# First block's LoRA chain by single tiles and ahead of the second block, second weight unit read in round 6, last keys turned for three tiles

### What does this kernel compute?

```python
h = take(W, ids) + SCALING * (take(lora_A, ids) @ lora_B)        # rank 16
xn = layernorm(h)
# lightning attention: 16 heads of 128, a scan with a decayed state
q, k, v = split(silu(xn @ w_qkv))
scores = (q @ k.T) * decay ; state = block_decay * state + (k * k_decay).T @ v
o = scores @ v + (q * q_decay) @ state
o = norm_w * o * rsqrt(mean(o * o) + eps)
h = h + (sigmoid(xn @ w_gate) * o) @ w_out
xn = layernorm(h)
h = h + (silu(xn @ w_gate2) * (xn @ w_up)) @ w_down              # hidden 2048
```

### What was edited?

The first block's low-rank rows are cast, reduced, turned, multiplied and added one tile at a time; the four tiles have banks TK, O, Y and A. The second block's rows go through bank KV instead of C. ScalarE makes 4 instead of 6 decay tables ahead of the chain and its first two weight casts behind it, and normalises the first block ahead of copying the second block's turned rows. VectorE clears a_parts in GpSimd's place, does the first block's factors ahead of the weight splits, and of the second block's four additions three behind the first block's low parts; the raw copies are a function of their own, placed later. The low rows of block 3 come ahead of the factors of block 2, and the weight splits of round 2 ahead of the last raw copies. Every block is turned tile by tile. The second weight unit is read in round 6 and no longer behind the last V store. The second half's keys are turned and scaled for three tiles and not four.

```diff
@@ -274,7 +274,7 @@
...
                 sp.dma_start(b_raw[row:row + RANK, :], lora_b).then_inc(b_in, DMA)
-            sp.dma_start(slope[:, :], slopes.broadcast_to([P, HEADS])).then_inc(consts_in, DMA)
+            sp.dma_start(slope[:, :], slopes.broadcast_to([P, HEADS])).then_inc(slope_in, DMA)
             for x in range(KC):
@@ -328,13 +328,13 @@
...
                     sp.dma_start(ow_raw[:, :], wo[0]).then_inc(ow_loaded, DMA)
+                if r == 6:
+                    load_unit(1, weights_of(1, 0))
             for c in range(BT):
...
             sp.wait_ge(tab_stored, DMA)
-            load_unit(1, weights_of(1, 0))
             def load_table(c):
@@ -440,7 +440,6 @@
...
             nc.gpsimd.memset(b_raw, 0.0).then_inc(b_zeroed, 1)
-            nc.gpsimd.memset(a_parts[:, :, :].bitcast(F32), 0.0).then_inc(a_zeroed, 1)
             nc.gpsimd.iota(exponent_i[:, 0:P], pattern=[[-1, P]], base=0, channel_multiplier=1
@@ -677,18 +676,25 @@
...
             def lora_high(n):
+                tiles, at = slice(BT * START[n], BT * (START[n] + 1)), slice(BT * (n % 2), BT * (n % 2 + 1))
                 for c in range(BT):
                     act.wait_ge(gathered[BT * n + c], DMA)
-                act.wait_ge(a_zeroed, 1)
-                tiles, at = slice(BT * START[n], BT * (START[n] + 1)), slice(BT * (n % 2), BT * (n % 2 + 1))
                 for col in (0, 32):
...
+            def first_lora_rows(c):
+                act.wait_ge(gathered[c], DMA)
+                act.wait_ge(a_zeroed, 1)
+                for col in (0, 32):
+                    nc.scalar.copy(a_parts[:, BT * START[0] + c, col:col + RANK], a_tok[:, c, :]).then_inc(a_hi_done, 1)
+                act.wait_ge(a_turned, c + 1)
+                nc.scalar.copy(tile(aT, c), C[0:PARTS, c * P:(c + 1) * P]).then_inc(aT_ready, 1)
             def keep_lora_rows(n):
-                act.wait_ge(a_turned, n + 1)
-                if n:
-                    act.wait_ge(delta_done, BT * n)
-                nc.scalar.copy(aT[:, :], C[0:PARTS, :]).then_inc(aT_ready, 1)
+                act.wait_ge(a_turned, BT + n)
+                act.wait_ge(delta_done, BT * n)
+                nc.scalar.copy(aT[:, :], (KV if n == 1 else C)[0:PARTS, :]).then_inc(aT_ready, 1)
@@ -746,21 +752,21 @@
...
             nc.scalar.copy(loraB[:, :], b_raw).then_inc(b_hi_done, 1)
+            act.wait_ge(exponents, 4)
+            act.wait_ge(slope_in, DMA)
+            for h in range(4):
+                decay_table(h)
+            for c in range(BT):
+                first_lora_rows(c)
             for x in (0, 1):
                 split_v(x, 0)
-            act.wait_ge(exponents, 4)
-            act.wait_ge(consts_in, 2 * DMA)
-            for h in range(6):
-                decay_table(h)
-            lora_high(0)
-            keep_lora_rows(0)
-            for h in range(6, HEADS):
+            for h in range(4, HEADS):
                 decay_table(h)
...
             lora_high(1)
+            normalise(0)
             keep_lora_rows(1)
-            normalise(0)
             xn_high(0)
@@ -792,6 +798,7 @@
...
+            act.wait_ge(consts_in, DMA)
             for m in range(2 * GROUPS):
@@ -822,7 +829,8 @@
...
                 act.wait_ge(k_turned, 2 * c.s + beta + 1)
-                nc.scalar.activation(k_tok[:, beta, :], (TK, A)[beta][:, :], ACT.Copy, scale=decay_k
+                cols = slice(0, (SCANS - BT if beta else BT) * P)
+                nc.scalar.activation(k_tok[:, beta, cols], (TK, A)[beta][:, cols], ACT.Copy, scale=decay_k
                                      ).then_inc(k_tok_done, 1)
@@ -1006,10 +1014,16 @@
...
                 tiles, at = slice(BT * START[n], BT * (START[n] + 1)), slice(BT * (n % 2), BT * (n % 2 + 1))
-                dve.wait_ge(a_hi_done, 2 * n + 1)
+                dve.wait_ge(a_hi_done, 2 * BT + 2 * n - 1)
                 nc.vector.tensor_tensor(a_parts[:, tiles, 64:64 + RANK], a_tok[:, at, :],
...
                                         ).then_inc(a_parts_done, 1)
+            def first_lora_low(c):
+                at = BT * START[0] + c
+                dve.wait_ge(a_hi_done, 2 * c + 1)
+                nc.vector.tensor_tensor(a_parts[:, at, 64:64 + RANK], a_tok[:, c, :],
+                                        a_parts[:, at, 0:RANK].bitcast(F32), ALU.subtract).then_inc(a_parts_done, 1)
@@ -1097,6 +1111,9 @@
...
                                             ).then_inc(xn_lo_done, 1)
+            def keep_raw(n):
+                half, beta = START[n] // 2, START[n] % 2
                 if n == 2:
@@ -1135,39 +1152,49 @@
...
+            nc.vector.memset(a_parts[:, :, :].bitcast(F32), 0.0).then_inc(a_zeroed, 1)
             dve.wait_ge(exponents, 3)
...
                                     ).then_inc(b_ready, 1)
+            first_lora_low(0)
+            for c in range(BT):
+                if c + 1 < BT:
+                    first_lora_low(c + 1)
+                add_deltas(0, (TK, O, Y, A), (c,))
+                statistics_early(0, (c,))
+            scale_and_shift(0)
             for x in (0, 1):
                 split_v(x, 0)
-            lora_low(0)
-            for c in range(BT):
-                add_deltas(0, turn_banks, (c,))
-                statistics_early(0, (c,))
             lora_low(1)
-            scale_and_shift(0)
             for x in (2, 3):
                 split_v(x, 0)
-            add_deltas(1, v_banks)
+            add_deltas(1, v_banks, (0,))
             xn_low(0)
+            add_deltas(1, v_banks, range(1, BT))
+            keep_raw(0)
             statistics_early(1)
...
             xn_low(1)
+            keep_raw(1)
             lora_low(2)
...
                 split_v(x, 1)
+            lora_low(3)
             scale_and_shift(2)
-            lora_low(3)
             add_deltas(3, turn_banks)
             xn_low(2)
+            keep_raw(2)
             statistics_early(3)
...
             xn_low(3)
-            for r in range(2, GROUPS + 1):
+            for x in range(KC):
+                split_v(x, 2)
+            keep_raw(3)
+            for r in range(3, GROUPS + 1):
                 for x in range(KC):
@@ -1405,11 +1432,23 @@
...
         def _(pe):
+            def first_lora_rows(c):
+                pe.wait_ge(a_parts_done, c + 1)
+                pe.wait_ge(a_hi_done, 2 * (c + 1))
+                nc.tensor.transpose(C[0:PARTS, c * P:(c + 1) * P], a_parts[:, BT * START[0] + c, :].bitcast(F32),
+                                    ident[:, :]).then_inc(a_turned, 1)
+            def first_delta(c):
+                pe.wait_ge(aT_ready, c + 1)
+                pe.wait_ge(b_ready, 1)
+                nc.tensor.matmul((TK, O, Y, A)[c][:, :], tile(aT, c), loraB[:, :], start=True, stop=True
+                                 ).then_inc(delta_done, 1)
             def turn_lora_rows(n):
-                pe.wait_ge(a_parts_done, n + 1)
-                pe.wait_ge(a_hi_done, 2 * (n + 1))
+                pe.wait_ge(a_parts_done, BT + n)
+                pe.wait_ge(a_hi_done, 2 * (BT + n))
                 for c in range(BT):
-                    last = nc.tensor.transpose(C[0:PARTS, c * P:(c + 1) * P],
+                    last = nc.tensor.transpose((KV if n == 1 else C)[0:PARTS, c * P:(c + 1) * P],
                                                a_parts[:, BT * START[n] + c, :].bitcast(F32), ident[:, :])
@@ -1418,31 +1457,23 @@
...
-            def turn_xn(n, by_tile=False):
-                if by_tile:
-                    for c in range(BT):
-                        pe.wait_ge(xn_ready, BT * n + c + 1)
-                        for kc in range(KC):
-                            turned = nc.tensor.transpose(tile(turn_banks[kc], c), tile(xn_tok[:, c, :], kc), ident[:, :])
-                            if c == BT - 1:
-                                turned.then_inc(xn_turned, 1)
-                    return
-                pe.wait_ge(xn_ready, BT * (n + 1))
-                for kc in range(KC):
-                    for c in range(BT):
-                        last = nc.tensor.transpose(tile(turn_banks[kc], c), tile(xn_tok[:, c, :], kc), ident[:, :])
-                    last.then_inc(xn_turned, 1)
+            def turn_xn(n):
+                for c in range(BT):
+                    pe.wait_ge(xn_ready, BT * n + c + 1)
+                    for kc in range(KC):
+                        turned = nc.tensor.transpose(tile(turn_banks[kc], c), tile(xn_tok[:, c, :], kc), ident[:, :])
+                        if c == BT - 1:
+                            turned.then_inc(xn_turned, 1)
             pe.wait_ge(const_step, 3)
-            turn_lora_rows(0)
-            pe.wait_ge(aT_ready, 1)
-            pe.wait_ge(b_ready, 1)
-            deltas(turn_banks)
+            for c in range(BT):
+                first_lora_rows(c)
+                first_delta(c)
             pe.wait_ge(h_ready, BT)
             turn_lora_rows(1)
-            pe.wait_ge(aT_ready, 2)
+            turn_xn(0)
```

(14 more changed lines are left out.)

### Where does the old version spend its time?

The page is one execution under the profiler, slowest core; times in us unless marked ns, Lnnn a source line. Parts: engine busy times, 40 slices in busy tenths (PEclk is TensorE's granted clock), DMA queues, the critical chain, the costliest instruction groups (busy, mean ns, idle before and its releaser), DMA issues.

```text
span 1645.2 us, 25036 instructions
## 1 busy us (share of the span) xinstructions
PE 1591.5 (97%) x8032; PEld 1338.9 (81%) x8032; DVE 1085.2 (66%) x1718; ACT 732.2 (45%) x1240; POOL 985.7 (60%) x1000
## 2 busy tenths in 40 slices
PE   4999989999999999999999999999999998999998
PEld 3778778888888888888888888888778886888886
DVE  5623115666666666755677666677998788877786
ACT  5444335444444446444546544463434434333332
POOL 4100117667656766876777667678786668566651
PEclk9999999999999999999999999999999999999999
DMA  6544532222122212131223122113221111411111
GB/s 206 176 141 142 167 106 65 62 64 67 57 61 63 68 57 61 48 123 61 77 68 94 52 64 68 59 62 122 65 96 52 56 48 39 154 57 49 53 51 64
DMA packets 97389, 133.41 MB, mean 81 GB/s; under 512 B 6128, under 2 KB 45040, under 8 KB 97312
## 3 DMA queue, kind: packets, MB, share of 16 engines
q1 hardware_dynamic: 96032, 128.10, 25.0%
q0 software_dynamic: 1280, 4.33, 0.8%
HBM read 100.93 MB, written 31.47 MB: 80 GB/s over the span
## 4 chain that ended last, share of the span: by engine, by line
PE 89%; DVE 6%; issue 2%; POOL 1%; ACT 1%; DMA 1%; POOLq 0%; SPq 0%; ACTq 0%; DVEq 0%
PE bank_b L1402 7%; PE bank_b L1404 7%; PE bank_b L1403 7%; PE bank_a L1402 5%; PE bank_a L1404 5%; PE bank_a L1403 5%; PE bank_c L1402 4%; PE bank_c L1404 4%; PE bank_c L1403 4%; PE bank_st L1549 3%; PE bank_st L1403 2%; PE bank_st L1402 2%; PE bank_st L1404 2%; PE bank_kv L1402 2%; PE bank_kv L1403 2%; PE bank_kv L1404 2%
## 5 line engine op out<-in xcount | busy, mean ns | idle before, releaser
L464 POOL TENSOR_TENSOR w_lo<-wsum,w_hi 128x512 fp32r<-128x512 f32 x160 | 214.5, 1341 | 107.5 <-ACT w_hi L715 63.6
L470 POOL TENSOR_TENSOR wsum<-wraw 128x256 f32<-128x256 f32 x80 | 62.2, 777 | 340.5 <-DMA wraw<-attn_w 285.5
L464 POOL TENSOR_TENSOR w_lo<-wraw,w_hi 128x512 fp32r<-128x512 f32 (+1 forms) x160 | 162.8, 1027 | 57.4 <-ACT w_hi L720 34.1
L1402 PE MATMUL bank_b<-xs_hi,w_hi 128*128 128x512 f32 x480 | 189.0, 394 | 7.6 <-DVE u L1190 6.4
L1404 PE MATMUL bank_b<-xs_hi,w_lo 128*128 128x512 f32 x480 | 188.6, 393 | 0.0
L1403 PE MATMUL bank_b<-xs_lo,w_hi 128*128 128x512 f32 x480 | 188.0, 392 | 0.0
L819 ACT CAST o_hi<-o 128x512 fp32r<-128x512 f32 x128 | 79.0, 617 | 146.6 <-DVE o L1328 105.5
L1402 PE MATMUL bank_a<-xs_hi,w_hi 128*128 128x512 f32 x320 | 129.4, 404 | 4.6 <-ACT u L741 4.6
L464 POOL TENSOR_TENSOR ow_lo<-ow_raw,ow_hi 128x512 fp32r<-128x512 f32 x64 | 89.4, 1397 | 68.3 <-ACT ow_hi L736 68.3
L715 ACT CAST w_hi<-wsum 128x512 fp32r<-128x512 f32 x80 | 49.9, 624 | 172.8 <-PE bank_c L1404 87.4
L1404 PE MATMUL bank_a<-xs_hi,w_lo 128*128 128x512 f32 x320 | 125.5, 392 | 0.0
(11 more groups left out here) (277 smaller groups left out, 4336.0 us busy)
## 6 DMA issues: line engine op xcount, KB each, us to landing
wraw<-attn_w SPq DMA_DIRECT2D x48, 512.0 KB, 3.8
v_store<-v_out SPq DMA_DIRECT2D x64, 256.0 KB, 2.2
v_toks<-v_store SPq DMA_DIRECT2D x32, 512.0 KB, 3.6
wraw<-ffn_w SPq DMA_DIRECT2D x32, 512.0 KB, 3.7
v_raw<-v_w SPq DMA_DIRECT2D x32, 256.0 KB, 4.0
ow_raw<-wo SPq DMA_DIRECT2D x32, 256.0 KB, 2.7
ow_raw<-wd SPq DMA_DIRECT2D x32, 256.0 KB, 2.6
tab<-t_store SPq DMA_DIRECT2D x32, 128.5 KB, 3.2
```

The lines of the kernel that those rows point to most:

```text
L464: return nc.gpsimd.tensor_tensor(to, x, y, ALU.subtract)
L470: nc.gpsimd.tensor_tensor(wsum[:, 2, :], wraw[:, 1, 0:256], wraw[:, 1, 256:512], ALU.add).then_inc(w_sum, 1)
L1402: nc.tensor.matmul(to, w[0], x[0], start=start, stop=False, skip_group_check=True)
```

### How long did it take before?

| what | us |
|---|---|
| median of 3 runs | 1647.53 (1647.07 to 1647.61) |
| the profiled execution's own time | 1646.93 |
| its span | 1645.2 |
| TensorE busy | 1591.5 (97%) |
| VectorE, ScalarE, GpSimd busy | 1085.2, 732.2, 985.7 |
| TensorE busy in 0 to 10, 10 to 20, 20 to 30 us | 0.00, 3.14, 5.95 |
| TensorE busy in 60 to 70, 80 to 100 us | 7.75, 16.28 |
| TensorE busy in 100 to 150, 150 to 250 us | 50.00, 94.97 |
| normalising of the first block begins | 23.84 |

### What did the forecast say?

TensorE was taken as the bound, almost without a gap outside the first 94 us and one hole at 240 us. Keys 3.5, weight unit 6 and start 8.5 sum to 18 us, so 1629.5 us; range 1625 to 1636 us.

### What happened to the run time?

The edit saved 1.2% of the run time.

| | before | after |
|---|---|---|
| median, us | 1647.57 (1647.07 to 1648.11, 4 runs) | 1628.55 (1627.41 to 1629.42, 4 runs) |
| ratio | | 0.9884 (0.9867 to 0.9901) |
| the profiled execution's own time, us | 1646.93 | 1628.05 |
| its span, us | 1645.2 | 1626.3 |
| mean granted clock of TensorE | 0.989 | 0.994 |

The kernel is 19.0 us faster. Between the two kernels the busy share of TensorE hardly moves (96.7 to 97.4%), while the span loses 18.9 us: 11.2 us of idle time and 7.7 us of busy time, for a product at the lower clock counts as busy too. These two traces agree so far as the share says little of the change.

A forecast was written before the change was run, and what follows sets the result against it.

The forecast's parts named there:

- Last keys: Second half's key turns: one turn of 0.108 us leaves TensorE in each of 32 slots, without new waits, 3.5 us.
- Second weight unit: Hole near 240 us: weights loaded two rounds sooner remove nearly all of a 6.9 us excess; 6 us counted.
- The two moves in VectorE's order: Block 3's low rows: 2.25 us wait and 1.6 us slow products end; round 2's splits: most of 2.2 us wait.
- The first block: Start of the kernel: first V product moves from 30.52 us to about 28.4, and some 1.3 us lasts.
- Turning by tile: Turns of the early blocks on TensorE: turning tile by tile hides most of two turns of 1.7 us.
- the first stage: The kernel's start, first 94 us: all terms there together 8.5 us, of which VectorE may keep 3.

### Why was the prediction right, and where a step missed?

The forecast was 1629.5 us, 18 us less than before, and the kernel took 1628.55. The main causes of the outcome are three gaps in TensorE's work that closed, with the products at the lower clock behind them, and one piece of work taken off it: TensorE's waits for low LoRA rows (2.25 us), for round 2's weights (2.24 us) and for the first keys (3.83 us), and one turn of keys in each of 32 slots. They were measured apart: two moves in VectorE's order alone gave 1641.18 us against 1647.07 (ratio 0.9965), the second weight unit read in round 6 alone gave 1638.52 (0.9951), and the keys turned for three tiles alone gave 1643.01 (0.9975). Together, with the start of the first two blocks and the turning left as they were, they gave 1629.88 us, nearly the whole change, and the start and the turning alone gave nothing (1647.85 us against 1647.35).

The forecast began by saying that outside the first 94 us and one hole at 240 us TensorE runs almost without a gap. That reading was too generous: the kernel before also waits 2.99 us at 672 us, 2.47 at 1125, 4.60 at 1390 and 3.89 at 1635, and the changed kernel still has all four.

**Last keys: right.** The forecast took 32 turns of 0.108 us off TensorE, 3.5 us, with no new wait. In the changed kernel the matmuls behind the turn follow 0.33 us after it, where they followed after 0.43:

```profile
590.22 0.49 PE L1570 MATMUL bank_a<-ident,kk 128*128 128x128 f32 x3
590.55 1.06 PE L1592 MATMUL bank_kv<-v_toks,k_tok 128*128 128x128 f32 x8
```

**Second weight unit: right.** The forecast said that ScalarE stood in a cast of weights that landed at 240.44 us, and that TensorE waited behind it for the keys; of 11.1 us between the end of the first unit and the start of the second, 6.9 were too many and 6 would go. The chain of waits of the kernel before shows this road:

```profile
231.10 2.16 DMA v_store<-v_out
...
234.35 6.02 DMA wraw<-attn_w
...
240.44 0.72 POOL wsum L470
...
242.61 0.62 ACT w_hi L715
243.23 0.15 ACT kk L871
```

The last V store, then two loads of v issued ahead of the weights, then 6 us until the weights land, then sums and a cast; the cast does not feed the keys, it only stands before them in ScalarE's program. After the change the stage is 6.4 us shorter, and with the load alone it was 6.5. Of the 0.9 us held back for a late table or a late v about half was needed.

**The two moves in VectorE's order: right, and somewhat too small.** The forecast gave 3.9 us to block 3's low LoRA rows: a wait of 2.25 us and 1.6 us of products at the lower clock behind it. The third tile of round 1 came 3.8 us sooner (69.55 to 65.73). For the weight splits of round 2 ahead of raw copies it took most of a 2.2 us wait, and the wait fell to 0.8; with the two moves alone it was gone. What it left out is that this hole, too, had slow products behind it: the gain grew from 5.7 us at the first product of round 2 to 7.4 us at the end of V, as the stretch from 90 to 100 us went from a clock of 0.83 to 1.00.

**The first block: wrong.** The step that failed is "the first V product moves from 30.52 us to about 28.4, and some 1.3 us of that lasts". It moved to 30.03, where the six kernels of this case with the old start have 30.16 to 31.05, and none of it lasted. With all that the change does to the first two blocks alone, and the turning by tile, the kernel took 1647.85 us against 1647.35 (ratio 1.0003, interval 0.9993 to 1.0012): nothing. The rows of the changed kernel, from its timeline, show how the lead is used up:

```profile
15.59 4.91 ACT L750 ACTIVATE acc<-exponent,slope 128x257 f32<-128x257 f32 x12
...
19.71 0.16 DVE L1104 SCALAR_TENSOR_TENSOR shift<-mv,rstd 128x4 f32<-128x4 f32 x1
...
21.72 2.93 ACT L704 ACTIVATE xn_tok<-rows,shift,rstd 128x512 f32<-128x512 f32 x4
...
26.16 0.70 PE L1457 MATMUL bank_a<-loraB,aT 96*128 96x512 f32 x1
...
26.89 0.69 DVE L1033 SCALAR_TENSOR_TENSOR rows<-bank_a,rows 128x512 f32<-128x512 f32 x1 [3.76 <-PE bank_a L1457]
27.50 0.68 DVE L1112 TENSOR_TENSOR xs_lo<-bank_c,xs_hi 128x512 fp32r<-128x512 f32 x1
...
39.23 0.16 DVE L1104 SCALAR_TENSOR_TENSOR shift<-mv,rstd 128x4 f32<-128x4 f32 x1
```

The first block's shift is ready at 19.71, 3.9 us sooner than before (23.64; the forecast had 5), but ScalarE is at its 12 decay tables and the casts behind them until 21.7, so 2.1 us are left (its normalising began at 23.84; the forecast had 3). The second block's delta is behind all turns of the first on TensorE, at 26.16; VectorE waits for it 3.76 us and adds it before the first low part, which then starts at 27.50 instead of 27.98. That was the half microsecond. The three other additions now stand behind the low parts, so the second block's shift comes at 39.23 where it came at 37.93, and the lead is gone at its first product (45.90 to 45.99).

**Turning by tile: wrong.** The forecast had it hide most of two turns of 1.7 us. For block 2 it hid nothing. The changed kernel:

```profile
65.55 2.92 ACT L704 ACTIVATE xn_tok<-rows,shift,rstd 128x512 f32<-128x512 f32 x4
...
68.52 0.27 PE L1464 MATMUL bank_c<-ident,xn_tok 128*128 128x128 f32 x1
...
70.19 0.47 PE L1429 MATMUL bank_kv<-v_hi,xs_hi 128*128 128x512 f32 x1
...
70.20 0.59 ACT L712 CAST xs_hi<-bank_c 128x512 fp32r<-128x512 f32 x1 [0.82 <-PE bank_c L1464]
```

The kernel before:

```profile
72.44 0.63 PE L1433 MATMUL bank_c<-ident,xn_tok 128*128 128x128 f32 x4
...
73.16 0.59 ACT L706 CAST xs_hi<-bank_c 128x512 fp32r<-128x512 f32 x1
```

TensorE comes to the turns at 68.52 us, when all four tiles have been normalised (65.55 + 2.92 = 68.47), so it turns the four at a stretch in 1.67 us, as it did before (72.44 to 74.13). For block 3 it does overlap, and hides 0.4 us: from the end of the third V tile, TensorE's short waits and the turns together take 2.7 us (81.63 to 84.37), where a wait of 1.48 us and 1.7 us of turns took 3.2.

It also has a price that the forecast did not count. Turned tile by tile, all four banks are complete only at the end, so ScalarE's first cast of block 2 comes 1.68 us after the first turn (68.52 to 70.20); turned bank by bank it came after 0.72 (72.44 to 73.16). VectorE's chain to round 2 starts at these casts. From the first cast of block 3 to round 2's first product it is 3.85 us in the changed kernel (84.38 to 88.23) and 3.85 with the two moves alone (84.44 to 88.29), where the blocks are turned bank by bank: the second is 1.0 us behind at the last V tile of round 1 (85.41 against 84.37) and only 0.06 us behind when round 2 begins. What tile order hides on TensorE is lost again in the 0.8 us wait for round 2's weights. With the start and the turning alone this wait even grew, from 2.2 to 3.2 us, and the stretch from that cast to round 2 was as long as before (88.81 to 95.04, against 87.73 to 93.97).

Two terms of the first stage, then, gave nothing: 1.3 us for the first block and up to 3.4 us for the turns. That the total still came within 1 us is in part luck. The stage's four terms, taken whole, come to 10.8 us (1.3, 3.9, 3.4 and 2.2); the forecast counted 8.5 without a share for each, and the 3 us that VectorE might keep were not in its sum. It gave 7.4, because slow products that the forecast did not count went with the wait for v_lo. The unit was forecast at 6 us and gave 6.4, and the rest at 3.5 and gave 5.1.

The 1.6 us that the turns do not explain are the balance of later stretches in which the same work ran at the lower clock in one of the two executions alone. At 712 us of the kernel before, behind a wait of 0.30 us, products ran at the lower clock; at 697 us of the changed kernel, behind one of 0.35 us, they did not. The gain grew there from 15.3 to 16.9 us. By 1390 us it was 20.0, after one more slow stretch at 1125 us that only the kernel before has, and the end of the kernel, behind the last wait, took 11.8 us where it had taken 10.4, which left 18.9. In the kernel with the keys alone, too, the gain grew by 1.7 us in the slot around 712 us, where one turn is worth 0.11. So these 1.6 us are not shown to be a property of the change.

### What carries over to other kernels?

A gap on the engine that sets the time is best removed by asking what stands before the awaited instruction in its own engine's program: in three of three cases here it was work that the waiting engine did not need yet (a root chain, raw copies, a cast of the next weights), and putting it later or feeding it sooner closed all or most of the gap. A lead at the front of a pipeline is worth only what is left of it at the first point where the bound engine is busy without a pause: 3.9 us of lead at the first block's factors were 0.5 us at the first product and 0 at the second block. And turning by tile hides time only where TensorE arrives before the last tile is made, which one row of the timeline tells; where all tiles go through the same banks it also makes the first bank ready later, here by 1 us.

### What did the runs show of the hardware?

A hole of 2.25 us in TensorE's work, at 64 us, was followed by products 0.43 us apart, at a granted clock of 0.83 for the stretch, where they are 0.23 us apart otherwise: eight or so such products added 1.6 us to the hole. Both levels are seen: 0.43 us is the one at 1.2 GHz, 0.23 the one at 2.4. When the hole was removed (two kernels that changed VectorE's order alone did that) the slow products went too, and the stretch stood at 1.00. The Trainium skill, page "TensorE: Matmul & The Clock Gate", section "What's actually happening", says that the array gets only part of its clock pulses after it has been idle; the traces agree where slow products are seen behind a hole, with holes as short as this one.

But the same idle time did not bring slow products each time. The stretches below hold the same work, first in the kernel before, then in the changed one:

```profile
710.00:720.00 10.00, 9.70 (x47) 8.14 (x46) 5.88 (x9) 2.18 (x5) 7.46 (x8) 0.83 0.28 83
1120.00:1130.00 10.00, 7.53 (x26) 5.74 (x25) 6.62 (x8) 2.14 (x4) 10.00 (x8) 0.83 0.01 2
```

```profile
695.00:705.00 10.00, 9.65 (x61) 8.51 (x61) 7.59 (x13) 1.79 (x4) 7.57 (x8) 1.00 0.28 80
1105.00:1115.00 10.00, 8.79 (x37) 6.96 (x38) 7.25 (x11) 1.66 (x3) 9.81 (x8) 1.00 0.15 33
```

In the second pair a wait of 2.47 us, ending at 1124.89, was followed by slow products before (the clock was 0.83), and one of 2.62 us, ending at 1106.21, by none after (1.00). In the first pair the waits were 0.30 and 0.35 us. What decides between the two was not tried. Nor does the clock explain all by which executions of one kernel differ: 29 of the kernel before ran from 1643.25 to 1649.82 us with mean clocks between 0.988 and 0.992, the slowest of them at 0.991. A difference of 1 or 2 us between two single executions therefore cannot be told from this spread.
